# Two heads of a pair swap row halves in odd batches; the state product gets its own PSUM space per batch; score products in quarters

## The edit

In odd batches, the head that had rows 0 to 63 of its pair has rows 64 to 127, and the other the reverse: in `bh`, `ch`, `state`, `dec` and everything that writes or reads them. For this the rotation matrices are kept three to a pair (first, second, first head), and a rotation is two matmuls of 256 columns, one for the even batches and one for the odd. `to_heads` is two sets of four matmuls of 64 columns. In `outputs` the state product of the second batch goes to bank `dA`, that of the first stays in `ybank`. In `products`, four stationary pieces of 32 columns take the place of two of 64. The banks of rotations, of the state heads and of the transposes of the input are dealt out anew, and with them some waits and the order: `to_heads` comes after the projection of x, the state addition after the second `head`, the first `combine` of the last group ahead of its second `scores`.

```diff
-        xt_bank = (gp0, gp1, dA, dB)
+        xt_bank = (gp0, gp1, dB, gp0)
...
+        def rows_of(j, b):
+
+            half = DS * (j ^ (b % 2))
+            return slice(half, half + DS)
...
             def scores(it, n):
...
-                for j in range(2):
-                    v = decay(n).rearrange("p (q j) t -> p j q t", j=2)[:, j]
-                    m = nc.vector.tensor_tensor(v, cbank[j][:, :].rearrange("p (q t) -> p q t", q=2), v, ALU.mult)
+                tiles = decay(n).rearrange("p (q j) (b t) -> p q (j b) t", j=2, b=2)
+                for bank, v in ((cA, tiles[:, :, 0::3, :]), (cB, tiles[:, :, 1:3, :])):
+                    m = nc.vector.tensor_tensor(v, bank[:, :].rearrange("p (q j t) -> p q j t", q=2, j=2), v, ALU.mult)
...
             def combine(it, g, i):
...
-                nc.vector.tensor_tensor(yc[:, half], ybank[i][:, 256:512], ecum[:, g % 2, half], ALU.mult).then_inc(t1_ok.sem, 1)
+                step = 256 + (1 - i) * TOK + i * T
+                start = i * TOK + 256
+                inter = four[:, start:start + 2 * step].rearrange("p (b c) -> p b c", b=2)[:, :, 0:T]
+                nc.vector.tensor_tensor(yc[:, half].rearrange("p (b t) -> p b t", b=2), inter,
+                                        ecum[:, g % 2, half].rearrange("p (b t) -> p b t", b=2), ALU.mult).then_inc(t1_ok.sem, 1)
...
             def main(it, pre):
                 for g in range(NG):
                     scores(it, 2 * g + 1)
                     if g == 0:
                         silu(it, 0)
-                    else:
-                        update_state(it, g - 1)
...
                         head(it, g + 1, 0, 1)
                     elif pre:
                         low_half(it + 1, 0)
+                    if g:
+                        update_state(it, g - 1)
+                    combine(it, g, 0)
                     if g + 1 < NG:
-                        combine(it, g, 0)
                         for j in hidden_units(g):
                             hidden(it, j)
                         head(it, g + 1, 1, 0)
                     scores(it, 2 * g + 2)
-                    if g + 1 == NG:
-                        combine(it, g, 0)
...
             def products(it, n):
...
-                            r = slice(DS * j, DS * j + DS)
+                            r = rows_of(j, b)
                             tok = (2 * i + b) * T
-                            for half in range(0, T, T // 2):
-                                m = mm(cbank[j][half:half + T // 2, (2 * q + b) * T:(2 * q + b + 1) * T],
-                                       bh[r, g % 2, q, tok + half:tok + half + T // 2], ch[r, g % 2, q, tok:tok + T],
+                            for part in range(0, T, T // 4):
+                                m = mm(cbank[j ^ b][part:part + T // 4, (2 * q + j) * T:(2 * q + j + 1) * T],
+                                       bh[r, g % 2, q, tok + part:tok + part + T // 4], ch[r, g % 2, q, tok:tok + T],
                                        start=True, stop=True, skip_group_check=True)
...
             def outputs(it, n):
...
-                else:
-                    pe.wait_ge(yc_ok.sem, yc_ok.at(it, n - 2))
+                if n > 1:
+                    pe.wait_ge(yc_ok.sem, yc_ok.at(it, n - 1))
...
-                if i == 1 and g + 1 < NG:
-                    pe.wait_ge(head_ok.sem, head_ok.at(it, 4 * g + 6))
...
-                for b in range(2):
-                    for h in range(HG):
+                for h in range(HG):
+                    for b in range(2):
                         q, j = h // 2, h % 2
                         tok = 2 * i + b
                         rows = slice(HD * h, HD * h + HD)
-                        r = slice(DS * j, DS * j + DS)
-                        m = mm(ybank[i][rows, 256 + b * T:256 + (b + 1) * T], state[r, 2 * g + q, tok, :],
-                               ch[r, g % 2, q, tok * T:(tok + 1) * T], start=True, stop=True, skip_group_check=True)
+                        r = rows_of(j, b)
+                        into = dA[rows, i * T:(i + 1) * T] if b else ybank[i][rows, 256:256 + T]
+                        m = mm(into, state[r, 2 * g + q, tok, :], ch[r, g % 2, q, tok * T:(tok + 1) * T], start=True, stop=True,
+                               skip_group_check=True)
...
             def to_heads(it, g):
...
-                for h in range(HG):
-                    q, j = h // 2, h % 2
-                    m = mm(state_bank(g)[DS * j:DS * j + DS, q * 128:q * 128 + 128].rearrange("p (b d) -> p b d", b=NB),
-                           mh[:, g * HG + h, :], fs[:, :, HD * h:HD * h + HD], start=True, stop=True, skip_group_check=True)
+                into = gp1[:, 0:256].rearrange("p (q b d) -> p q b d", q=2, b=NB)
+                for e in range(2):
+                    for h in range(HG):
+                        q, j = h // 2, h % 2
+                        m = mm(into[rows_of(j, e), q, e::2, :], mh[:, g * HG + h, :], fs[:, e::2, HD * h:HD * h + HD],
+                               start=True, stop=True, skip_group_check=True)
...
             def rotate(it, g, q, which):
...
-                pair = 2 * g + q
-                mm(head_bank(g, q, which)[:, :], rot[0:NR, which, 2 * pair:2 * pair + 2, :].rearrange("p j n -> p (j n)"),
-                   trig[0:NR, :], start=True, stop=True).then_inc(rot_mm.sem, 1)
+                into = head_bank(g, q, which)[:, :].rearrange("p (c e t) -> p c e t", c=2, e=2)
+                angles = trig[0:NR, :].rearrange("p (c e t) -> p c e t", c=2, e=2)
+                for e in range(2):
+                    m = mm(into[:, :, e, :], rot[0:NR, which, 2 * g + q, e:e + 2, :].rearrange("p j n -> p (j n)"), angles[:, :, e, :],
+                           start=True, stop=True, skip_group_check=True)
+                m.then_inc(rot_mm.sem, 1)
...
             def main(it, pre):
...
                     products(it, 2 * g + 1)
                     if g:
-                        to_heads(it, g - 1)
                         pe.wait_ge(fs_ok.sem, fs_ok.at(it, g))
...
                         project(gp0, (g + 1) * P).then_inc(x_mm.sem, 1)
-                        rotate(it, g + 1, 0, 1)
                     elif pre:
                         turn_u(n, 0)
+                    if g:
+                        pe.wait_ge(gate_ok.sem, gate_ok.at(it, g + 1))
+                        to_heads(it, g - 1)
+                    if g + 1 < NG:
+                        rotate(it, g + 1, 0, 1)
                     outputs(it, 2 * g + 1)
                     products(it, 2 * g + 2)
```

More of the change, by code:

```diff
@@ L144, in mixer @@
         mh = sb("mh", [NF, NH, DS])
-        rot = sb("rot", [P, 2, NH, DS], F16)
+        rot = sb("rot", [P, 2, NH // 2, 3, DS], F16)
         trig = sb("trig_h", [P, TOK], F16)
@@ L201, in decay, with feat_bank @@
             return ld[:, k] if k < LD_SLOTS - 2 else ld_late[:, k - (LD_SLOTS - 2)]
-        banks = [ctx.enter_context(nc.psum_tensor(f"bank{i}", [P, TOK], F32)) for i in range(8)]
-        gp0, gp1, dA, dB, cA, cB, y0, y1 = banks
+        banks = [ctx.enter_context(nc.psum_tensor(f"bank{i}", [P, TOK], F32)) for i in range(4)]
+        gp0, gp1, cA, cB = banks
+        four = ctx.enter_context(nc.psum_tensor("four", [P, 4 * TOK], F32))
+        y0, y1, dA, dB = (four[:, k * TOK:(k + 1) * TOK] for k in range(4))
         cbank, ybank = (cA, cB), (y0, y1)
-        xt_bank = (gp0, gp1, dA, dB)
+        xt_bank = (gp0, gp1, dB, gp0)
         def head_bank(g, q, which):
[L210 to L216, removed]
+            return dA if g == 0 and which else dB
+        def feat_bank(g):
+            return gp1 if g == NG - 1 else gp0
+        def rows_of(j, b):
+            half = DS * (j ^ (b % 2))
+            return slice(half, half + DS)
         def col(name, i=0, rows=slice(0, P)):
@@ L249, in mixer @@
         we_ok, gdt_ok, hm_ok, hm_mm, gw_ok = count("we_ok", 1), count("gdt_ok", 1), count("hm_ok", 1), count("hm_mm", 1), count("gw_ok", 1)
-        dend_ok, dend_mm, dec_ok = count("dend_ok", 1), count("dend_mm", 1), count("dec_ok", 2)
+        dend_ok, dend_mm, dec_ok = count("dend_ok", 1), count("dend_mm", 1), count("dec_ok", 4)
         sq_ok, ms_mm, ms_ln, rms_ok, bcn_ok = count("sq_ok", 1), count("ms_mm", 1), count("ms_ln", 1), count("rms_ok", 1), count("bcn_ok", 1)
@@ L290, in mixer @@
         rot_hi = arena[0:NR, 2 * NH * DS:4 * NH * DS]
-        rot_of = rot[0:NR].rearrange("p w h n -> p (w h n)")
+        rot_of = rot[0:NR].rearrange("p w q j n -> p (w q) (j n)")[:, :, 0:2 * DS]
+        by_pair = lambda a: a.rearrange("p (x c) -> p x c", c=2 * DS)
         bias_up, bias_down, bias_part = scales[:, 19:20], scales[:, 20:21], scales[:, 21:22]
@@ L476, in main @@
                     pool.wait_ge(y_mm.sem, y_mm.at(it, 2 * g + 2))
-                    pool.wait_ge(dec_ok.sem, dec_ok.at(it, 2))
+                    pool.wait_ge(dec_ok.sem, dec_ok.at(it, 4))
```

(58 more changed lines are left out.)

## What the kernel has to compute

```python
proj = jnp.einsum('bsd,kd->bsk', u, W_in)
...
Bm, Cm = (rot(Bm), rot(Cm))
...
a = g * jnp.exp(A * dt) + 0.5 * trap
gdtB = (g * dt)[..., None] * Bm

def step(h, inp):
    a_t, gb_t, c_t, x_t = inp
    h = a_t[:, :, None, None] * h + x_t[..., None] * gb_t[:, :, None, :]
    y = jnp.einsum('bhpn,bhn->bhp', h, c_t) + D[None, :, None] * x_t
    return (h, y)
...
y = ys.transpose(1, 0, 2, 3) * jax.nn.silu(z)
return jnp.einsum('bsk,dk->bsd', y.reshape(b, s, D_INNER), W_out)
```

## Baseline

| | before |
|---|---|
| median of the runs | 4581.74 us |
| profiled execution, its own time | 4580.73 us |
| its span | 4578.9 us |
| TensorE (PE) matmul busy | 4428.7 us, 97% |
| TensorE weight load (PEld) busy | 2773.6 us, 61% |
| VectorE (DVE) busy | 3836.3 us, 84% |
| ScalarE (ACT) busy | 3169.3 us, 69% |
| GpSimd (POOL) busy | 1972.5 us, 43% |
| TensorE on the chain that ended last | 79% of the span |
| matmul instructions | 50880 |

### Profiler output for the unedited kernel

One profiled execution on the slowest core, in us unless ns is written; L12 is line 12 of the kernel. 1 busy time (PEld: TensorE's weight loads), 2 busy tenths in 40 slices (PEclk: granted clock), 3 DMA queues, 4 the chain that ended last, 5 costly groups with the idle time before them and its releaser, 6 DMA issues.

```text
span 4578.9 us, 138853 instructions
## 1 busy us (share of the span) xinstructions
PE 4428.7 (97%) x50880; PEld 2773.6 (61%) x50880; DVE 3836.3 (84%) x6715; ACT 3169.3 (69%) x7496; POOL 1972.5 (43%) x1676
## 2 busy tenths in 40 slices
PE   1999999999999999999999999999999999999999
PEld 0566666666666666666666656666666666666665
DVE  6788888888888888888888888888888888888886
ACT  3677777677776777776777777777767776767775
POOL 3443444444445444444444444433444344444444
PEclk9999999999999999999999999999999999999999
DMA  4333323333223333223333233332233332333321
GB/s 113 96 120 103 98 68 100 122 113 99 90 74 114 120 108 100 70 92 122 120 99 97 72 102 122 112 100 78 85 115 120 103 99 69 98 122 116 100 89 67
DMA packets 364083, 458.29 MB, mean 100 GB/s; under 512 B 15267, under 2 KB 277667, under 8 KB 362915
## 3 DMA queue, kind: packets, MB, share of 16 engines
q1 hardware_dynamic: 363622, 450.86, 30.8%
HBM read 413.05 MB, written 37.75 MB: 98 GB/s over the span
## 4 chain that ended last, share of the span: by engine, by line
PE 79%; DMA 7%; DVE 6%; issue 4%; SPq 4%; DVEq 0%; ACT 0%; POOL 0%; ACTq 0%; POOLq 0%
PE bank L1076 26%; PE bank L1106 10%; DMA xn<-in_u_dram 7%; PE bank L1248 5%; PE bank L1241 5%; PE bank L1240 5%; PE bank L1127 5%; PE bank L1135 5%; PE bank L1227 4%; PE bank L1176 4%; PE bank L1150 2%; PE bank L1142 2%; DVE ld L839 2%; SPq L331 1%; SPq L348 1%
## 5 line engine op out<-in xcount | busy, mean ns | idle before, releaser
L539 ACT ACTIVATE ld<-ld,gw 128x128 f32<-128x128 f32 x3072 | 935.9, 389 | 43.0 <-POOL ld L466 42.0
L1076 PE MATMUL bank<-x_hi,w_hi 128*128 128x512 f16 x2304 | 877.6, 381 | 17.1 <-DVE x_lo L802 11.8
L1076 PE MATMUL bank<-x_hi,w_lo 128*128 128x512 f16 x2304 | 875.2, 380 | 0.0
L1076 PE MATMUL bank<-x_lo,w_hi 128*128 128x512 f16 x2304 | 875.1, 380 | 0.0
L481 POOL TENSOR_TENSOR state<-state,dec 128x256 f32<-128x256 f32 x256 | 161.7, 632 | 1119.4 <-PE bank L1135 1109.7
L466 POOL TENSOR_SCALAR_AFFINE_SELECT ld<-ld 128x1024 f32<-128x1024 f32 x384 | 429.6, 1126 | 437.9 <-DMA ld<-cum_all 437.9
L839 DVE TENSOR_TENSOR ld<-bank,ld 128x512 f32<-128x512 f32 x768 | 493.1, 684 | 144.4 <-PE bank L1106 144.4
L1106 PE MATMUL bank<-arena 64*64 64x128 f32 x16384 | 565.2, 275 | 0.0
L554 ACT ACTIVATE sig<-bank,scales 128x512 f32<-128x512 f32 x256 | 175.9, 687 | 475.1 <-PE bank L1076 475.1
L488 POOL TENSOR_TENSOR res<-res,bout_bc 128x512 f32<-128x512 f32 x128 | 178.3, 1393 | 750.6 <-DMA res<-in_u_dram 750.6
L1106 PEld LDWEIGHTS bank<-arena 64*64 64x64 f32 x16384 | 441.4, 132 | 96.6 <-issue 64.3
(11 more groups left out here) (164 smaller groups left out, 8951.9 us busy)
## 6 DMA issues: line engine op xcount, KB each, us to landing
ld<-cum_all SPq DMA_DIRECT2D x384, 512.0 KB, 5.1
ecum<-ecum_all SPq DMA_DIRECT2D x256, 256.0 KB
arena<-cum_all SPq DMA_DIRECT2D x128, 512.0 KB, 6.8
xn<-in_u_dram SPq DMA_DIRECT2D x32, 1024.0 KB, 10.4
res<-in_u_dram SPq DMA_DIRECT2D x128, 256.0 KB, 5.6
out_dram<-res SPq DMA_DIRECT2D x128, 256.0 KB, 2.1
arena<-in_w_in_dram SPq DMA_DIRECT2D x4, 1216.0 KB, 9.0
wo<-in_w_out_dram SPq DMA_DIRECT2D x1, 2048.0 KB
```

The costliest lines, as they stand in the source:

```text
L539: e = nc.scalar.activation(v, v, ACT.Exp, bias=gw[:, 2 * i + b, h:h + 1])
L1076: m = mm(bank[:, :], w[:, k, c0:c0 + P], x[:, k, :], start=(k == 0 and i == 0), stop=(k == KD - 1 and i == 2))
```

## On the chip

Change in run time: +0.83%.

The changed kernel takes 4616.68 us (median of four, 4614.24 to 4630.63), the kernel before 4581.6; the ratio is 1.0083, with a 95% interval of 1.0062 to 1.0103. The change makes the kernel slower by 0.8%. The profiled execution is the longest of the four (4630.63 us), so what is read from its trace comes out somewhat high.

The account below looks back on a forecast made before the run. The prediction took TensorE as the bound in the eight head groups of each iteration, with VectorE close behind. It summed 4582 - 108 + 22 + 19 to about 4515 us, range 4430 to 4620.

Parts of the forecast that it names:

- the one on the score products: Score products: four places already fill the array, 0.84 us; quarters on eight places take again 0.84, so no gain expected.
- The way to the other side: Quartered scores: issue limit near 25 ns, 0.84 us more in 512 calls, ending near 5010 us; chance of slower 0.26.
- The saving of 0.21 us per state product: State product: eight array places instead of four take 0.21 us instead of 0.42, in 512 calls, saving 108 us.
- the price of 105 ns for an instruction: State product: a full-array f32 instruction of 128 columns was taken as about 105 ns, from four in 0.42 us.
- What comes back: Part of the gain lost again: 22 us in the last group and 19 us in groups that carry normalisation.
- The last group: Last group: state addition and combine ahead of the scores make TensorE wait about 0.7 us, 22 us in all.
- Normalisation: Groups that carry normalisation: VectorE has 0.2 us of slack, so some 0.3 us is lost in two of eight, 19 us.

## Review

### Why the prediction was wrong

The prediction was 4515 us, faster; the kernel became slower, 4616.68 us against 4581.6. That lies just inside the upper end of the stated range (4620), but on the other side of no change.

**The main cause.** TensorE runs out of instructions after the loop's branch. The score products in quarters (four pieces of 32 columns where there were halves, two of 64), split rotations and split state heads raise the matmuls of the program from 50,880 to 70,336, each with its weight load. TensorE reaches the end of the first instruction packets of each iteration before the next one is there, and stands for 2.1 us on average (66.3 us in 31 times) in the middle of a block of state products, with no semaphore to wait for. It resumes 2.67 us after the next packet starts, within 0.12 us (standard deviation). In half of the iterations the granted clock then falls to 1.2 GHz for a stretch, worth about 0.8 us more per iteration on average. The first of the eight groups takes 14.73 us where it took 12.15. With all score products put back in halves, and all else of the change kept, the stop goes and the kernel takes 4568.0 us, though the packets come at the same times after the branch. With only the first two of an iteration's sixteen put back, the stop and the half-clock stretches go, the first group takes 11.88 us, and the kernel 4560.1 us, less than before the change. With quarters alone put into the kernel before, the same stop comes at another line after about as many instructions (48.8 us in 31 times), and the kernel takes 4606.9 us.

The page Runtime: NRT & Kernel Launch of the Trainium skill (Instruction fetch mechanics) says that instructions come in blocks of 16 KiB, 256 of them, that crossing a border is mostly hidden, and that a taken branch breaks the prefetch. The packets of 16.4 KB agree. "Mostly hidden" holds for most of the 19 packets of an iteration, in which TensorE stops only twice for nothing that the profile shows, but not for the one that decides, and the costly stop comes some 15 us after the branch and not at it.

**The step that failed** is the one on the score products: that 64 pieces on eight places of the array stream as long as 32 on four, so that nothing was to be expected from quarters. The streaming was nearly right: the block takes 1.07 to 1.09 us where it took 1.03 to 1.04. But the step counted columns, and not instructions that must be fetched: 16,384 of the 19,456 added matmuls are the quarters', and quarters alone made the kernel before 0.6% slower. The profile before had the row for it: 7.31 MB of instructions in 446 packets, about 14 for each of 32 iterations, says that the program is fetched anew in each.

**The way to the other side** that the prediction named, that small instructions can't start closer than about 25 ns, did not happen: 64 weight loads and 64 matmuls passed in 1.07 us, which is 17 ns for each pair. This rival had the direction of the outcome, by a mechanism that isn't at work here.

**The saving of 0.21 us per state product**, from eight places of the array working in place of four, came nearly as forecast: from its start to the next block's the state product went from 0.57 us to 0.38, and to 0.25 where a score block follows. The size has some luck in it: the price of 105 ns for an instruction was read from a row of weight loads, while the four matmuls of that block took 0.49 us to the next block's start, 123 ns each. A group gained less, 0.29 us in place of the expected 0.42 (12.74 to 12.45 us), since the score blocks and the split state heads each cost 0.03 to 0.06 us more, and the projection that now stands ahead of the state heads 0.09.

The Trainium skill's page TensorEngine Tiling (Array Packing), Key Properties, says that a change of the tiling mode drains the engine, and that tiles work independently. The next block starts 0.13 us sooner where it is a score block of the same shape (64x32), which agrees. State product and score block together took 1.61 us before, 1.52 with quarters alone, 1.41 with the change and scores in halves, and 1.31 with the whole change: the pieces of one shape are worth about 0.1 us there. The group's other score block, which follows another shape, gives 0.05 us of it back.

**What comes back** was named in part. The last group, where a state addition and a combine now stand ahead of the scores, was priced at 0.7 us of waiting; 0.45 was measured, on average over 30 iterations. Normalisation was to cost 0.3 us in two groups; those two groups gained all the same (12.50 and 12.45 us). Two costs were not foreseen. At the end of the fifth group TensorE waits about 0.6 us for VectorE's rotated rows (18.8 us in 31 times), so that group takes 13.12 us where it took 12.74. And with the instruction stop gone, TensorE meets VectorE's wait for the next input in the second group, which the kernel before had as well: with the first two score products in halves and the statistics of that input one group later, the kernel takes 4541.3 us, 40 us less than before the change. What the later statistics would give the kernel before was not measured. The predicted 4515 us was not reached by any kernel here.

**What stays open.** Why the next packet starts only 13 to 15 us after the branch, and why TensorE resumes more than 1 us after that packet's transfer ends. The packet's start goes by time and not by progress: it comes 13.6 to 14.7 us after the branch on average in all kernels measured, whether some 350 instructions have gone by (before the change) or about 460 (after it). The packets late in an iteration go by progress: in the changed kernel each from the eighth on starts at nearly the same instruction every time (standard deviation 1 to 17). The 16 DMA engines are busy throughout from 8 to 20 us after the branch, at 200 to 400 GB/s, and the packet may queue behind those transfers, but no run moved them. Also open is the rest of the second group, 13.27 us against 12.44 with four score products in halves and the statistics later, of which part is a wait for VectorE's scores, and when a stop at the loop's head appears.

### What to carry to other kernels

Cutting a matmul into smaller pieces costs instructions even where the array's time stays the same: in a loop whose program is fetched anew in each iteration, compare the instruction packets per iteration, and look after the branch for stops that wait for nothing. Spend the extra instructions away from the first blocks after the branch: taking 128 of them out of the first group made the kernel 56 us faster here, though part of that, 0.59 us an iteration, came at the branch itself, where a shorter stop went because the packets' borders had moved too. When a stop goes, look for the wait that it hid before its whole length is booked as gain.

### What the runs showed of the hardware

- TensorE resumed 2.67 us (standard deviation 0.12) after the start of the instruction packet that it lacked, in the changed kernel, 2.70 us (0.12) in the kernel before with quarters, and 2.55 us (0.09) at the later stop in the fourth score product, though the packet itself was in transfer for only 1.1 to 1.4 us.
- The lower clock came in 15 of 30 iterations of the changed kernel, those with stops of 1.66 to 3.03 us; the other 15 had stops of 0.56 to 2.54 us, so a stop of such a length is followed by it only sometimes. With quarters alone it came in 4 of 30 (1.82 to 2.28 us). The kernels without that stop, the one before among them, had such a stretch in at most one iteration.
- 64x32 pieces in two row halves and four column places do work side by side: 16 state products of 128 columns take 0.25 to 0.38 us to the next block's start, where four places took 0.57.
- The loop's branch took 2.8 to 3.7 us on average in iterations where two instruction packets start within 6 us after it, and 0.36 to 0.83 us where only one does. With quarters alone both occur in one run: 0.49 us in the 5 iterations with a packet shortly before the branch, 2.84 us in the other 25. The first score block after it then starts no sooner there (3.86 and 3.84 us); in the changed kernel it does (4.07 us, and 3.48 with the first two score products in halves).
